# Fillers among turns and logits, a new share of one-hot rows, a marker ahead of the last sums, and a swapped order of two DVE steps in an expert loop

**Profiler page.** One profiled execution on the slowest core, in us unless ns is written; L12 is line 12 of the kernel. 1 busy time (PEld: TensorE's weight loads), 2 busy tenths in 40 slices (PEclk: granted clock), 3 DMA queues, 4 the chain that ended last, 5 costly groups with the idle time before them and its releaser, 6 DMA issues.

```text
span 348.7 us, 6227 instructions
## 1 busy us (share of the span) xinstructions
PE 306.7 (88%) x1939; PEld 209.0 (60%) x1940; DVE 209.9 (60%) x677; ACT 163.1 (47%) x268; POOL 153.7 (44%) x202
## 2 busy tenths in 40 slices
PE   7789898989798799899979968999899899899970
PEld 2344344546346465658868325878778778778760
DVE  5767855551768967786788884354353453454472
ACT  3567687466572563453354061343333333333352
POOL 5964799210120150111132076466566566566342
PEclk9999999999999999999998789999999999999996
DMA  7404240300000420000003001111111111112272
GB/s 225 126 2 149 65 157 4 123 1 5 1 2 0 144 98 1 3 0 2 0 2 121 0 2 53 30 37 44 45 38 39 45 38 41 41 38 43 57 269 100
DMA packets 9847, 19.08 MB, mean 55 GB/s; under 512 B 2400, under 2 KB 3776, under 8 KB 9824
## 3 DMA queue, kind: packets, MB, share of 16 engines
q1 hardware_dynamic: 7328, 13.67, 11.8%
q0 software_dynamic: 2496, 5.12, 5.5%
HBM read 13.99 MB, written 4.65 MB: 53 GB/s over the span
## 4 chain that ended last, share of the span: by engine, by line
PE 62%; DVE 16%; issue 10%; ACT 5%; POOL 4%; DMA 1%; SPq 0%; ACTq 0%; DVEq 0%; POOLq 0%
PE ps L1238 48%; PE ps L1746 7%; DVE stats L546 2%; ACT hhT L1205 2%; PE ps L1343 2%; PE ps L1721 2%; DVE mx L603 2%; DVE xn L558 2%; POOL r_hot L511 1%; PE ps L1246 1%; DVE x L795 1%; POOL rstd L378 1%; DVE hg L722 1%; DVE mv L549 1%; ACT xnT L1231 1%
## 5 line engine op out<-in xcount | busy, mean ns | idle before, releaser
L505 POOL DMA_INDIRECT y_dram<-yb,dst_row x36 | 35.6, 989 | 40.7 <-DVE yb L948 35.8
L377 POOL TENSOR_SCALAR rstd<-mv 128x4 f32<-128x4 f32 x16 | 3.8, 236 | 99.6 <-DVE mv L549 99.6
L1205 ACT ACTIVATE hhT<-ps 128x512 f32<-128x512 f32 x39 | 23.4, 599 | 48.9 <-PE ps L1746 48.9
L1238 PE MATMUL ps<-dnT,hhT 128*128 x312 | 42.6, 280 | 3.7 <-ACT hhT L1205 3.1
L1238 PEld LDWEIGHTS ps<-dnT,hhT 128*128 128x128 f32 x312 | 37.8, 191 | 10.1 <-issue 8.0
L496 POOL DMA_INDIRECT xg<-xn_dram,src_row x39 | 38.0, 975 | 12.8 <-issue 9.7
L1199 ACT ACTIVATE gl<-ps 128x512 f32<-128x512 f32 x39 | 23.3, 597 | 35.3 <-PE ps L1238 22.8
L603 DVE TENSOR_REDUCE mx<-ps 128x4 f32<-128x308 f32 x64 | 27.8, 474 | 19.9 <-PE ps L1238 19.2
L1075 ACT ACTIVATE ex<-ps 77x1024 f32<-77x1024 f32 x32 | 30.9, 1016 | 16.7 <-PE ps L1238 16.7
L1238 PE MATMUL ps<-uphi,xghi 128*128 x78 | 34.3, 440 | 4.8 <-issue 2.6
L934 DVE CAST xghi<-ps 128x128 fp32r<-128x128 f32 x39 | 11.3, 290 | 33.2 <-PE ps L1721 25.8
(11 more groups left out here) (234 smaller groups left out, 614.0 us busy)
## 6 DMA issues: line engine op xcount, KB each, us to landing
uplo<-in_up_dram SPq DMA_DIRECT2D x8, 512.0 KB, 4.5
dnT<-in_down_dram SPq DMA_DIRECT2D x8, 256.0 KB, 5.3
xn_dram<-xn SPq DMA_DIRECT2D x4, 256.0 KB, 2.3
xn<-y_dram SPq DMA_DIRECT2D x4, 256.0 KB, 2.9
xnT<-y_dram SPq DMA_DIRECT2D x4, 256.0 KB
out_dram<-x SPq DMA_DIRECT2D x4, 256.0 KB
x<-in_x_dram SPq DMA_DIRECT2D x3, 256.0 KB, 3.7
xg<-xn_dram,src_row POOLq DMA_INDIRECT x39
```

Source lines behind the costliest of these rows:

```text
L505: g.indirect_dma_start(y_dram, bass.IndirectOffsetOnAxis(ap=dst_row[:, k:k + 1], axis=0), yl[:, k - LAST_Y, :] if k >= LAST_Y else yb[:, k ...
L1205: s.activation(hhT[:, s_, :, :].rearrange("p c t -> p (c t)"), bank[4], ACT.Copy).then_inc(act_hT, 1)
L1238: return pe.matmul(out_, lhsT, rhs, start=start, stop=stop, skip_group_check=True)
```

**Starting point.**

- runs of the kernel, us: 348.79, 347.11, 347.83 (median 347.83)
- the profiled execution's own time, us: 350.48
- its span, first to last instruction, us: 348.7
- busy share: PE, DVE, ACT, POOL: 88%, 60%, 47%, 44%
- mean granted clock of PE: 0.976
- chain that ended last: PE, DVE, issue, ACT, POOL: 62%, 16%, 10%, 5%, 4%

**Computes.**

```python
x = x + linear_attention_like(ctx, ctx, layernorm(x))        # 16 heads, feature map, softmax
x = x + moe(layernorm(x))                                     # 8 experts of width 64, top 2, shared expert
x = x + cross_attention(layernorm(x), ctx, ctx, mask)         # one head
# layer 1's expert layer, the stage that this case is about:
x3 = layernorm(x)                                             # 2048 rows of 128
probs = softmax(x3 @ gate_w.T); topw, sel = top_k(probs, 2)   # normalised weights
gate, up = split(x3 @ gate_up_w[e].T)                         # 2 x 512 for each expert e
x = x + sum_e combine[e] * ((up * gelu(gate)) @ down_w[e].T)
```

**Patch.**

- `HOT_POOL` has rows 22 to 25 (four), `HOT_ACT` 26 to 31 (six), so that DVE makes 0 to 21 (22 rows). `HOT_ORDER` follows, and fillers stand behind its positions 7, 11, 15, 19 and 23 rather than 15, 19 and 23.
- Turns of batches 2 and 3 have a filler behind the first and the second transpose, and one filler each stands ahead of the logits of batches 2 and 3.
- DVE's copy of `blk_e` gives a semaphore of its own, `dve_first`; PE waits for it and loads the first two experts before it waits for `dve_hot`. Of the nine fillers there three stay, three come behind the loads and two behind `experts`.
- In the loop `gate_up(k)` comes ahead of `copy_y(k-2)` on DVE. `down(k)` writes bank 6 for even k and bank 5 for odd k, and waits for the copy of y two blocks back rather than one.
- POOL writes one element (`last_mark`) behind its last scatter and gives `pool_last`; DVE waits for it behind the first choice's sums of batch 1.

```diff
@@ -62,12 +62,12 @@
 BR = 3 * GR
 
 
-HOT_POOL = range(21, 27)
-HOT_ACT = range(27, 32)
+HOT_POOL = range(22, 26)
+HOT_ACT = range(26, 32)
 AHEAD = 2
 ACT_Y = 1
 RING_D = 4
-HOT_ORDER = [0, 1, 2, 3, 4, 5, 6, 7, 8, 21, 22, 27, 23, 9, 10, 28, 11, 12, 24, 13, 14, 29, 15, 25, 16, 17, 30, 18, 26, 19, 31, 20]
+HOT_ORDER = [0, 1, 2, 3, 4, 5, 6, 7, 22, 23, 26, 8, 9, 27, 10, 11, 12, 24, 28, 13, 14, 29, 15, 16, 25, 17, 18, 30, 19, 20, 31, 21]
 XR = 4
 UNROLL = 8
 PACK = 6
@@ -203,6 +203,7 @@
         token = sb("token", [P, CH * NT])
         minus = sb("minus", [P, CH * NT])
         pcol = sb("pcol", [P, 1])
+        last_mark = sb("last_mark", [1, 1])
         b_one = sb("b_one", [P, CH * NT, NBLK], BF16)
         pad_row = sb("pad_row", [P, NBLK])
         m_ni = sb("m_ni", [P, 2, E1], I32)
@@ -265,7 +266,8 @@
         dve_cnt, pe_rank, dve_hot, pe_inv, dve_idx = (sem(n) for n in ("dve_cnt", "pe_rank", "dve_hot", "pe_inv", "dve_idx"))
         pe_xg, dve_xg, pe_up, act_gl, dve_h, pe_hT, act_hT, pe_y1, dve_y1 = (
             sem(n) for n in ("pe_xg", "dve_xg", "pe_up", "act_gl", "dve_h", "pe_hT", "act_hT", "pe_y1", "dve_y1"))
-        act_bhot = sem("act_bhot")
+        pool_last = sem("pool_last")
+        act_bhot, dve_first = sem("act_bhot"), sem("dve_first")
         dve_posf, dve_bhot, dve_rhot, pool_rhot, act_rhot, act_dist, dve_src = (
             sem(n) for n in ("dve_posf", "dve_bhot", "dve_rhot", "pool_rhot", "act_rhot", "act_dist", "dve_src"))
         xn_stored = sem("xn_stored")
@@ -520,6 +522,7 @@
                     scatter(k - XR - 2)
             for k in range(NBLK - XR - 2, NBLK):
                 scatter(k)
+            g.memset(last_mark[:, :], 0.0).then_inc(pool_last, 1)
 
 
         @block.vector
@@ -906,7 +909,7 @@
             settle()
             step(v.tensor_scalar(m_kf[:, :], m_kf[:, :], float(E1 - 1), None, ALU.min))
             settle()
-            step(v.tensor_copy(blk_e[:, :], m_kf[:, :]))
+            v.tensor_copy(blk_e[:, :], m_kf[:, :]).then_inc(dve_first, 1)
             step(v.tensor_copy(used[:, :], m_ce[0:1, E1 - 1:E1]))
 
             end = NBLK - PACK + 3
@@ -945,12 +948,12 @@
                 v.wait_ge(pe_y1, k + 1)
                 if not first:
                     v.wait_ge(scattered[s], 8 * k - 8 * s)
-                v.tensor_copy(yb[:, s, :], bank[6][:, 0:D]).then_inc(dve_y1, 1)
+                v.tensor_copy(yb[:, s, :], bank[6 - s][:, 0:D]).then_inc(dve_y1, 1)
 
             def block_step(k, s, first=False):
                 split_xg(k + 1, 1 - s)
+                gate_up(k, s)
                 copy_y(k - 2, s, first)
-                gate_up(k, s)
 
             split_xg(0, 0)
             for k in range(2):
@@ -984,6 +987,8 @@
                 ins.then_inc(dve_out, 1)
             for b in range(ACT_Y, NB):
                 first_rows(b)
+                if b == ACT_Y:
+                    v.wait_ge(pool_last, 1)
             for b in range(ACT_Y, NB):
                 v.wait_ge(dve_y, (b + 1) * NI)
                 v.wait_ge(act_y, (b - ACT_Y + 1) * NI)
@@ -1214,7 +1219,7 @@
                     copy_hT(k0 + j - 1, 1 - j % 2)
             def last_y(k):
                 s.wait_ge(pe_y1, k + 1)
-                s.activation(yl[:, k - LAST_Y, :], bank[6][:, 0:D], ACT.Copy).then_inc(act_y1, 1)
+                s.activation(yl[:, k - LAST_Y, :], bank[6 - k % 2][:, 0:D], ACT.Copy).then_inc(act_y1, 1)
 
             for k in range(LOOP1, NBLK):
                 gelu(k, k % 2)
@@ -1237,8 +1242,10 @@
             def mm(out_, lhsT, rhs, start=True, stop=True):
                 return pe.matmul(out_, lhsT, rhs, start=start, stop=stop, skip_group_check=True)
 
-            def transpose_xn(k, b, dst):
+            def transpose_xn(k, b, dst, fills=0):
                 for i in range(NI):
+                    if 0 < i <= fills:
+                        mm(bank[3], identb[:, :], wide(identb[:, :].unsqueeze(1), P, 4, P))
                     if k < 2:
                         pe.wait_ge(dve_xn, (k * NB + b) * NI + i + 1)
                     else:
@@ -1629,10 +1636,10 @@
                              prT[:, b % 2, t * P:(t + 1) * P], Vo[:, b, :])
                 ins.then_inc(pe_o1, 1)
 
-            def turn_xn3(b):
+            def turn_xn3(b, n=0):
                 if b >= 2:
                     pe.wait_ge(xT_ready, 3 * NB + b - 1)
-                transpose_xn(3, b, bank[XT3[b]])
+                transpose_xn(3, b, bank[XT3[b]], n)
 
             def expert_logits(b):
                 pe.wait_ge(xT_ready, 3 * NB + b + 1)
@@ -1671,10 +1678,12 @@
             turn_xn3(1)
             expert_logits(0)
             fill(2, to=3)
-            turn_xn3(2)
+            turn_xn3(2, 2)
             expert_logits(1)
-            turn_xn3(3)
+            turn_xn3(3, 2)
+            fill(1, to=3)
             expert_logits(2)
+            fill(1, to=3)
             expert_logits(3)
             fill(3, to=3)
 
@@ -1705,12 +1714,12 @@
                 else:
                     pe.wait_ge(dve_rhot, n + 1)
                 ins = mm(bank[5][:, 0:NBLK], r_hot[:, n, :], b_hot[:, n, :], n == HOT_ORDER[0], n == HOT_ORDER[-1])
-                if n in HOT_ORDER[15:-8:4]:
+                if n in HOT_ORDER[7:-6:4]:
                     fill(1, to=3)
             ins.then_inc(pe_inv, 1)
             fill(3, to=3)
             pe.wait_ge(dve_src, 1)
-            fill(9, to=3)
+            fill(3, to=3)
 
 
             def turn_xg(k, r, first=False):
@@ -1751,9 +1760,9 @@
                 if drained:
                     pe.wait_ge(act_y1, drained)
                 elif not first:
-                    pe.wait_ge(dve_y1, k)
+                    pe.wait_ge(dve_y1, k - 1)
                 for c in range(4):
-                    ins = mm(bank[6][:, 0:D], hhT[:, s, c, :], dnT[:, bass.ds(e + c * P, P)], c == 0, c == 3)
+                    ins = mm(bank[6 - s][:, 0:D], hhT[:, s, c, :], dnT[:, bass.ds(e + c * P, P)], c == 0, c == 3)
                 ins.then_inc(pe_y1, 1)
 
             def block_step(k, j, e, e2, first=False):
@@ -1767,9 +1776,12 @@
             pe.wait_ge(dve_lo, E1)
             for e in range(E1):
                 pe.wait_ge(ld_dn[e], 16)
+            pe.wait_ge(dve_first, 1)
+            e = [pe.value_load(blk_e[0:1, k:k + 1], min_val=0, max_val=E1 - 1) * F1 for k in range(2)]
+            fill(3, to=3)
             pe.wait_ge(dve_hot, 1)
-            e = [pe.value_load(blk_e[0:1, k:k + 1], min_val=0, max_val=E1 - 1) * F1 for k in range(2)]
             e += experts(LOOP0)
+            fill(2, to=3)
             turn_xg(0, 0, first=True)
             pe.wait_ge(dve_xg, 1)
             cols = [bass.ds(e[0] * 2 + a * F1, F1) for a in range(2)]
@@ -1802,8 +1814,8 @@
             turn_h(last - 1, 1 - last % 2)
             down(last - 2, last % 2, e[-3])
             turn_h(last, last % 2)
-            down(last - 1, 1 - last % 2, e[-2], drained=1)
-            down(last, last % 2, e[-1], drained=2)
+            down(last - 1, 1 - last % 2, e[-2])
+            down(last, last % 2, e[-1], drained=1)
 
 
 _INS = ["x", "ctx_1024", "mask_BxSxS2_ik0", "L0_ffn_Ws2", "L0_ffn_bs1", "L0_ffn_route_scale", "L1_xattn_bo"]
```

**Estimate beforehand.** No single bound: waits by stage, a loop ring of 6.45 to 6.56 us per pair, and POOL's closing DRAIN. Terms -0.9 (logits), -0.45 (shares), -0.6 (entry), 0 (loop), -1.7 (end) sum to -3.65: 344.2 us, range 341.0 to 347.6.

**Outcome.** New time over old: 0.990, so faster.

The changed kernel takes 344.31 us (median of 4, 344.21 to 344.64) where the one before took 347.57 beside it (median of 4, 347.11 to 348.79): a ratio of 0.990, 95% interval 0.987 to 0.992. In a later comparison it took 344.48 for 348.69, a ratio of 0.9875 (0.985 to 0.990). Forecast were 344.2 us and "faster". The total was right. Behind it the mechanisms of the logits, the shares, the entry and the end held, but the size of three of those terms was off, and the loop, put at nothing, is 1.4 us shorter in the profiles for a reason that stays open.

What follows compares the result with a forecast made beforehand.

Steps and rivals of the forecast that it cites:

- logits term: Last layernorm's logits: fillers hold the clock, DVE starts routing 0.9 us earlier; bounds -1.0 and +1.2.
- Sixteen logits then take 2 x 0.9 at full clock where they took 3.42: Last layernorm: less a tail of some 0.15, the sixteen logits take 1.5 us less at full clock.
- rival B: Last layernorm's logits: the clock falls as before, 2.1 us worse than the sum, 346.3 us; chance 0.13.
- Shares: One-hot stage: POOL loses two rows, DVE's own count then comes last, at 206.42 for 206.87; gain 0.45 us.
- the worked-out 209.9: Loop entry: PE's first turn at 209.9 us for 211.42, after moved loads, two fillers and the earlier stage before.
- my bound of 1.1: Loop entry: upper bound of the gain from moving PE's loads, which was taken as 0.6 us; lower bound 0.
- The swap lets it run 1.2 us or more earlier ... so nobody gains: Loop: the gate product runs earlier, but its reader on PE still waits behind a down; gain 0.
- Rival D: Loop gets shorter: earlier gate product and second bank dissolve the late PE result, 4.5 us, giving 339.7; chance 0.15.
- "0" in the sum: Loop: the swap and the second bank change nothing; taken as 0, bounds -3 and +3 us.
- I let that DRAIN follow the scatter: End: POOL's closing DRAIN moves with its shortened last scatter, to 346.3 us; the end gains 1.7.
- Rival C: End: POOL's DRAIN doesn't hang on the scatter, or later sums set the end; 345.9 to 347.0 us; chance 0.15.
- With two banks the last block's product no longer waits: End: the last block's result comes forward by at least 0.29 us; its scatter can start at 338.87 for 339.22.

Runs made afterwards that it cites:

- no fillers: Changed kernel without the six fillers among the turns and logits of the last layernorm: 344.71 us, ratio 0.990 to the kernel before.
- before with marker: Kernel before plus only POOL's one-element write behind its last scatter and DVE's wait for it: 348.75 us for 349.98, ratio 0.995.
- old order: First follow-up: changed kernel with DVE's copy of y again ahead of the gate product, two PSUM banks kept: 344.37 us, ratio 0.991.
- one more sum: Changed kernel with DVE's wait for POOL's last write one sum later, five of twelve sums ahead of it: 344.39 us against 344.48.
- old entry: Changed kernel with PE's loads for blocks 0 and 1 behind dve_hot again and nine fillers behind dve_src: 345.32 us against 344.48.
- memsets: Changed kernel with twelve more one-element memsets on POOL behind its last write, which nothing waits for: 344.89 us against 344.48.
- old loop: Changed kernel with both loop edits put back, one PSUM bank for y and the copy ahead of the gate product: 347.06 us, ratio 0.992.
- one bank: Changed kernel with both halves of the loop writing y to one PSUM bank, gate product still ahead of the copy: 344.63 us, ratio 0.989.
- no marker wait: Changed kernel without DVE's wait for POOL's last write, which POOL still makes: 347.42 us, ratio 0.998 to the kernel before.
- old shares: Changed kernel with one-hot rows shared 21 DVE, 6 POOL, 5 ACT and the former order with three fillers: 347.28 us, ratio 0.9925.

**Why the prediction came out right, point by point.**

The second profiles of both kernels, of 349.08 and 344.29 us, cut as in the table above, with the terms of the prediction and what the experiments say:

| stretch | before | after | difference | predicted | by experiment |
|---|---|---|---|---|---|
| to the first routing operation | 191.14 | 191.25 | +0.11 | -0.9 | +0.4 where the clock holds, -1.2 where it falls |
| to the first gather | 15.26 | 14.84 | -0.42 | -0.45 | -0.44 (-0.3 to -0.6 over all profiles) |
| to the first turn | 3.87 | 2.89 | -0.98 | -0.6 | -0.84 |
| to block 2's copy | 15.18 | 15.27 | +0.09 | 0 | |
| fifteen pairs | 97.29 | 95.77 | -1.52 | 0 | neither edit alone; else open |
| to the end | 24.56 | 22.48 | -2.08 | -1.7 | -2.1; the marker -1.75 alone, -2.85 with the bank |

Without the line of the pairs the differences sum to -3.28 us; the medians differ by 3.26 in the first measurement and by 4.21 in the third comparison. The sum of the prediction was -3.65. That it came within 0.4 us of the first measurement is in part luck: its logits term is there in one pair of profiles and not in the other, the entry and the end each gave 0.2 to 0.4 more than summed, and the 1.4 to 1.5 us of the loop, in the sum as nothing, are in the medians as far as they belong to the change. (Four of its intermediate times, 191.65, 206.42, 210.35 and 348.50 us, are off by 0.02 in the adding up, which changes nothing.)

**Logits: right mechanism; the size holds only where the clock falls without the fillers.** The step "Sixteen logits then take 2 x 0.9 at full clock where they took 3.42" reads the earlier trace rows rightly. To see what the fillers do, measure from an event ahead of them, the start of batch 1's eight logits (187.30 in the earlier trace rows), to DVE's first routing operation. Over all fourteen profiles:

| | clock from 188 to 192 us | distance, us |
|---|---|---|
| ten profiles with the six fillers | full in all | 3.94 to 3.95 |
| without: kernel before, no fillers | falls to half between 188 and 189 us | 5.14, 5.14 |
| without: before with marker | falls to half shortly before 190 us | 4.35 |
| without: kernel before, second profile | full | 3.54 |

So the fillers do hold the clock in this place, as far as fourteen profiles can show it: it fell in three of four profiles without them and in none of ten with them (rival B). Where it would fall they win 1.2 us up to routing, and where it would hold they cost 0.41. The gain from the clock is 5.14 - 3.54 = 1.60, where 1.5 was summed, and the six cost 0.41 rather than 0.73. A fall that comes later costs as much in the end: PE stays at half clock to 196 us, its counting products come late, and DVE waits for one of them behind its routing. In the kernel before with the marker, which started routing 0.77 us ahead of the first profile, the first gather is at 207.70 for 207.72:

```profile
197.22 0.17 DVE L865 TENSOR_SCALAR m_ni<-ps 128x8 int32<-128x8 f32 x1 [0.84 <-PE ps L1243]
```

What the fillers are worth on average then depends on how often the clock would fall. By the medians it is 0.2 to 0.4 us (344.71 against 344.31 and 344.48), which cross comparisons and lie within what the spreads leave uncertain. They don't make all executions alike: old order, one more sum, old entry and memsets, all with these fillers, have executions at 345.8 to 346.6. The one of these that was profiled (old entry) has the early fall at 15 us instead.

**Shares: right, for the reason given**: what comes last is DVE's own count. That single differences hit 0.45 to 0.03 or better is luck of the profiles: the stretch takes 14.67 to 15.00 us in the ten profiles with the new shares, and 15.26, 15.28, 15.28 and, with the late count just shown, 16.03 with the old ones. One part of this is DVE's 22 rows, which take 3.79 us in some profiles and 3.95 in others; why is open. Another is the clock. Where it falls from 202 us on, PE's last product can come last after all; in two of the ten (old loop and one more sum) DVE waits 0.20 and 0.23 for it:

```profile
205.43 0.20 DVE L905 TENSOR_SCALAR row_i<-ps 128x39 int32<-128x39 int32 x1 [0.23 <-PE ps L1243]
```

In the first profile of the changed kernel the clock is also at 1.2 GHz there (0.50 in 204:206), in the second it holds, and both have 14.84.

**Entry: right mechanism, too small by 0.24.** I stayed above the worked-out 209.9 because the view named the DMA as the releaser of the earlier trace rows. That was right in this much: in the changed kernel the weight load of that turn still idles 0.22 us for the DMA, so loads and fillers now lie under the transfer, and no more is to be had from them:

```profile
209.04 0.14 PEld L1730 LDWEIGHTS ps<-ident,xg 128*128 128x128 f32 x1 [0.22 <-DMA xg<-xn_dram,src_row]
```

The gain, 0.75 to 0.98 by the profiles and 0.84 by the medians, lies between my 0.6 and my bound of 1.1.

**Loop: neither edit alone does anything, as argued; the pairs changed all the same.** The step "The swap lets it run 1.2 us or more earlier ... so nobody gains" is what the two fences of the first experiment show. But the fifteen pairs of all fourteen profiles fall into two groups that don't follow the edits:

| 95.75 to 96.17 us | 97.29 to 97.67 us |
|---|---|
| changed kernel, twice; old order; one bank; no marker wait; no fillers; old entry; one more sum; memsets | kernel before, twice; before with marker; old loop; old shares |

The old shares have the changed loop and long pairs. All four profiles of the second comparison are in the right column, all eight of the first and third in the left. Which chip it is doesn't decide it: the first two comparisons ran on one chip, the third on another. And in the second the kernel before was itself 1.5 us slower at its fastest execution (348.58 against 347.07 and 346.96), as much as fifteen pairs of 0.1. That speaks for a length that belongs to the set of executions. It isn't shown: no profile of the whole old loop was taken in the first or third comparison, and none of the whole changed kernel in the second, so a part of the 1.5 us may belong to the two edits together. Rival D would then have to explain why the old shares, ahead of the loop, lengthen its pairs as well. One pattern wasn't followed up: in the profiles of old order, old loop and old shares every fourth pair, so one in each round of the loop unrolled eight times, is 0.1 to 0.3 us longer than its neighbours. What sets the length of a pair stays open, and "0" in the sum was argued for the two edits rather than shown.

**End: right in its mechanism, and the largest part.** "I let that DRAIN follow the scatter" held in every profile. From the end of POOL's last instruction to the end of its DRAIN it is 6.46 us before (339.0 + 9.52 - 342.06), 6.48 after, 6.51 without the wait, 6.49 with the memsets, and 6.42 to 6.51 over all fourteen profiles, each good to 0.05. Rival C is out. The gain was put at 1.7, as I expected SyncE to set the new end at 347.0 in the old frame; it is 2.1, since both are done at the same time, 0.4 earlier than that. The sentence "With two banks the last block's product no longer waits" holds: from the last gate product to the scatter's start are 339.22 - 334.54 = 4.68 us before and 335.12 - 330.80 = 4.32 after, and the single bank in the changed kernel cost 0.32.

What the prediction missed is that these two terms aren't independent. The fourteen profiles hold all four combinations, this stretch hardly varies from one execution to another, and the other edits don't reach into it. From the start of the last gate product to the end of the span, in us:

| | one bank | two banks |
|---|---|---|
| DVE doesn't wait for the marker | 14.16, 14.14 | 14.93 |
| DVE waits | 12.40, 12.40, 12.44 | 12.05 to 12.11 (seven profiles) |

The gate products that this is counted from, in the first profiles of the kernel before (span 348.7) and of the changed kernel (342.9), without the wait (345.8) and in the kernel before with the marker (346.9):

```profile
334.54 0.69 DVE L942 TENSOR_TENSOR hh<-gl,ps 128x512 f32<-128x512 f32 x1 [1.56 <-ACT gl L1199]
...
330.80 0.69 DVE L945 TENSOR_TENSOR hh<-gl,ps 128x512 f32<-128x512 f32 x1 [1.93 <-ACT gl L1204]
...
330.87 0.69 DVE L945 TENSOR_TENSOR hh<-gl,ps 128x512 f32<-128x512 f32 x1 [1.93 <-ACT gl L1202]
...
334.50 0.69 DVE L945 TENSOR_TENSOR hh<-gl,ps 128x512 f32<-128x512 f32 x1 [1.56 <-ACT gl L1204]
```

(The eighth profile with two banks and the wait, the one with the memsets, has 12.37.) The bank alone makes the end 0.8 us later, and with the marker 0.3 earlier; the marker brings 1.75 without the bank and 2.85 with it. I had summed a gain of the bank and a gain of the marker. The reason by the traces: with two banks ACT scales the second choice's rows 0.77 us earlier against the gate product (334.40 - 330.87 = 3.53 for 338.84 - 334.54 = 4.30), so DVE's sums no longer pause for ACT, and the scatter falls among sums without a pause.

**What to carry to other kernels.**

Look for what the program's end waits for before shortening anything else: here outputs ready 3 us ahead were worth nothing, and a wait that delays them made the kernel faster. Take two profiles of a kernel, and each from the same comparison, before a difference of one execution (a fall of the clock, 0.1 us in each of fifteen rounds) becomes a term of a sum. Cut the traces at the last event ahead of an edit: the medians left the fillers at 0.2 to 0.4 us, uncertain, while this cut gave the same 3.94 to 3.95 in ten profiles. And test a wait in both kernels, the old and the new: 1.75 and 2.85 us are the same edit.

**What the runs showed of the hardware.**

- POOL's closing DRAIN (one of the instructions at the end of every engine's list) ends 6.42 to 6.51 us behind the end of POOL's last instruction, whether that is a scatter or a memset that touches one element, and whether the scatter took 0.97 or 3.79 us. It therefore doesn't wait for the transfers of the last scatter, at least not alone: 0.4 us of memsets moved it by 0.4.
- The last scatter is held up by DVE's sums: 0.97 us without them (in every profile above with the wait), 2.84 when DVE pauses for 0.48 within them, and 3.79 when it doesn't. In both profiles of the kernel before it ends with the sum ahead of that pause (342.06 beside 341.38 + 0.69 = 342.07; 340.66 beside 340.67), while a pause of 0.15 or 0.16 doesn't end it:

```profile
341.38 0.69 DVE L990 TENSOR_TENSOR x<-x,xnT 128x512 f32<-128x512 f32 x1 [0.16 <-ACT xnT L1231]
...
337.82 2.84 POOL L505 DMA_INDIRECT y_dram<-yl,dst_row  x1 [0.66 <-ACT yl L1217]
...
339.98 0.69 DVE L990 TENSOR_TENSOR x<-x,xnT 128x512 f32<-128x512 f32 x1 [0.15 <-ACT xnT L1231]
341.15 0.69 DVE L990 TENSOR_TENSOR x<-x,xnT 128x512 f32<-128x512 f32 x1 [0.48 <-ACT xnT L1231]
```

(the first row from the first profile of the kernel before, the others from the second.) The Trainium skill (SBUF — State Buffer, section "SBUF: two separate sides") has the two engines take a shared port pair in turn when a DVE instruction has two SBUF inputs and the GpSimd one reads SBUF, each blocked for the whole of the other's instruction. The stretched scatters agree with it in kind. But the scatter one block earlier runs wholly under sums of the same kind and takes 1.14 us (1.06 before) for 0.97, and here the trace doesn't agree. So which accesses of the scatter are held, and why only the last scatter's, stays open.
- Twelve one-element memsets in a row on POOL take 0.40 us together, while a single one shows 0.09.
- The granted clock falls to 1.2 GHz in different places in executions of one kernel: between 188 and 189 us and again near 206, or only from about 203 us, in the two profiles of the kernel before, from about 203 to 206 us or not at all in those of the changed one. In one of fourteen profiles it falls near 15 us and makes all that follows some 1.5 us late. Six 128x512 products among the turns and logits (0.41 us) kept it at 2.4 GHz from 188 to 192 us in ten profiles of ten; without them it fell in three of four.
